# A fused layer on one core: the lower half of a rotated turn one turn later on VectorE, and the first statistics spread from ScalarE's queue

## Chip, cores and metric

One core of one Trainium2 chip. The metric is the device time of one execution in microseconds; the median of three runs of the kernel before is 3475.5 us (3474.69 to 3477.35).

## The reference, cut to what matters

Everything is float32: 2 x 2048 tokens of width 1024, 32 query heads and 8 key/value heads of width 32, and a feed-forward part with 8 low-rank adapters.

```python
xn  = _layernorm(x)                               # (x - mean) / sqrt(var + eps) per token
q, k, v = xn @ Wq.T, xn @ Wk.T, xn @ Wv.T
q, k = q * cos + _rotate_half(q) * sin, k * cos + _rotate_half(k) * sin
attn = softmax(where(causal, q @ k.T * scale, min))
x = x + (attn @ v) @ Wo.T + ffn(xn)               # ffn: base product, bias, the two best adapters
```

The change touches the first line to the third: layer norm, the q, k and v products and the rotation.

## The kernel before

The kernel runs four blocks one after the other, with a barrier of all engines between them: `project_qkv` (layer norm, q, k, v, rotation), `feed_forward`, `attention`, `output`. Float32 products are made of three passes over an upper and a lower half of each operand: the upper half is a rounded copy (ScalarE), the lower half is what the copy leaves out (VectorE subtracts).

`project_qkv` goes over 16 pairs of 128-token tiles (`PAIRS`, m). Each pair has five turns (`TURNS`, j) of 256 output columns: four of q, one of k; and then the value product. For each pair the engines do this:

- VectorE `stats` (L419) takes mean and variance of two tiles, two pairs ahead; GpSimd `rstd_of` (L273) makes the inverse deviation; SyncE `spread_stat` (L183) writes the statistics of 256 tokens to a DRAM row and, when both parts have landed, reads that row back into all 128 partitions (`stat_rows`).
- GpSimd `less_mean` (L279, subtraction at L283) and VectorE `by_rstd` (L428, product at L431) normalise the next pair's transposed activations `xt`, in two halves each. ScalarE `x_hi` (L326) and VectorE `x_lo` (L440) split them into `xt_hi` and `xt_lo`. `xt` has one buffer, the halves have two.
- TensorE `pair` multiplies: 48 matmuls per turn, 48 for the values. It waits for the pair's `xt_hi` and `xt_lo`, and in each turn until the same turn of the pair before has been read from its PSUM bank (`cs_ok`). In pair 0 (`first_products`) it goes weight by weight through all turns, so that these end together.
- VectorE `rotary` (L443) multiplies a finished turn by the cosine and the sine table (L451, L452); GpSimd `rotate` (L292, L293) joins the products to `rot`; ScalarE `f_hi_copy` (L339) makes the upper half `f_hi`, once the stores of two turns before have landed; VectorE `f_lo_sub` (L457) makes the lower half `f_lo`; SyncE `store` (L234) stores both. All these tiles have two buffers, taken in turn. GpSimd's `rotate` waits for the lower half of two turns before (`fl_ok`).

Each engine works through its instructions in the order written. On VectorE (`pair`, L471) it is: statistics, `by_rstd` of the next pair, and then per turn `rotary`, after turn 0 also `x_lo` of the next pair, and `f_lo_sub` of the same turn. On SyncE (`pair`, L241) it is: two tiles of x, `spread_stat`, the four stores of the next pair's activation halves, the load of `xt`, in pair 1 also the eight loads of the feed-forward weights (L255), ten stores of the turns, the value store, the rope table. All transfers of the block are issued by SyncE.

At the start SyncE issues two tiles, weight 0, `xt`, weights 1 and 2, and waits in `spread_stat(0)` (L208); after it come two tiles, the other weights (`STAGED` is 6 of 8) and the rope table. ScalarE rounds weights 0 to 2 (`upper_weights`, L318), then `x_hi(0)`, then the other weights; VectorE follows with `lower_weights` (L416).

Of the kernel before, what the change touches and what calls it, by code (L numbers as in the profile page):

```python
# [22 lines left out]
P = 128  # L23
# [13 lines left out]
PAIRS = TILES // 2  # L37
TURNS = QKH * HD // PAIR
# [33 lines left out]
def by_pairs(eng, count, tile):  # L72

    tile(0, 0)
    tile(1, 1)
    with eng.Fori(1, count // 2 - 1) as i:
        tile(2 * i, 0)
        tile(2 * i + 1, 1)
    tile(count - 2, 0)
    tile(count - 1, 1)  # L80


def before(n, k):

    return isinstance(n, int) and n < k


def wait_alone(eng, sem, value, waited):


    eng.wait_ge(sem, value)
    eng.sem_inc(waited, 1)
# [9 lines left out]
def project_qkv(nc, x, x_cols, wqkv, wb, rope, early, wb_in, q_s, k_s, v_s, xt_s, stat_s):  # L102
    with ExitStack() as ctx:
        s = Scope(nc, ctx, "p1")
        STAGED = KT * WBW // QKVW
# [6 lines left out]
        stat = s.sb("stat", [P, 2, 2], F32)  # L112
        stat_rows = s.sb("stat_rows", [P, PAIR, 2], F32)
# [14 lines left out]
        waited = s.sem("waited")  # L128
# [9 lines left out]
        rstd_ok = s.sem("rstd_ok")  # L138
        stat_out = [s.sem("stat_out0"), s.sem("stat_out1")]
        stat_in = s.sem("stat_in")  # L140
        xc_ok = s.sem("xc_ok")
        xn_ok = s.sem("xn_ok")
# [16 lines left out]
        def stored(m, u, j):  # L159

            return 80 * (m - u) + 32 * ((TURNS * u + j) // 2)
# [4 lines left out]
        def _(sp):  # L166
            def load_x(n, i):
                if not before(n, 2):
                    wait_alone(sp, agg_ok, n - 1, waited)
                sp.dma_start(x_t[:, i, :], x[bass.ds(n * P, P), :]).then_inc(x_in[i], 16)  # L170
# [6 lines left out]
            def load_rope(m):  # L177
                if not before(m, 1):
                    wait_alone(sp, cs_ok, TURNS * m, waited)
                sp.dma_start(cos_sin[:].rearrange("p c t -> p (c t)"), rope[bass.ds(m * P, P), :]  # L180
                             ).then_inc(rope_in, 16)

            def spread_stat(m):  # L183

                for i in range(2):
                    wait_alone(sp, rstd_ok, 2 * m + i + 1, waited)
                    sp.dma_start(stat_s[bass.ds(m, 1), 2 * P * i:2 * P * (i + 1)].rearrange("o (p s) -> (o p) s", s=2),
                                 stat[:, i, :]).then_inc(stat_out[i], 16)
                if not before(m, 1):
                    wait_alone(sp, xn_ok, 2 * m, waited)  # L190
                for i in range(2):
                    wait_alone(sp, stat_out[i], 16 * m + 16, waited)
                sp.dma_start(stat_rows[:].rearrange("p t s -> p (t s)"),
                             stat_s[bass.ds(m, 1), :].rearrange("o c -> (o c)").partition_broadcast(P)
                             ).then_inc(stat_in, 16)

            def load_weights(k):
                if k >= STAGED:
                    sp.wait_ge(w_lo_ok, k - STAGED + 1)
                sp.dma_start(w_nat[:, k % STAGED, :], wqkv[k * P:(k + 1) * P, :]).then_inc(w_in[k], 16)  # L200
# [4 lines left out]
            load_xt(0)  # L205
            load_weights(1)
            load_weights(2)
            spread_stat(0)  # L208
            load_x(2, 0)
            load_x(3, 1)  # L210
            for k in range(3, STAGED):
                load_weights(k)
            load_rope(0)
            for k in range(STAGED, KT):
                load_weights(k)
# [97 lines left out]
        @block.scalar  # L313
        def _(act):
            def upper_weights(k):

                act.wait_ge(w_in[k], 16)
                act.activation(w_hi[:, k, :], w_nat[:, k % STAGED, :], ACT.Copy).then_inc(w_hi_ok, 1)  # L318

            def x_hi(m, u):  # L320
                for half, ks in enumerate(HALVES):
                    act.wait_ge(xn_ok, 2 * m + half + 1)
                    if half == 0 and not before(m, 2):
                        act.wait_ge(vm_ok, m - 1)
                        act.wait_ge(xt_out[u], 32 * (m - u))
                    act.activation(xt_hi[:, u, ks], xt[:, ks], ACT.Copy).then_inc(xh_ok, 1)  # L326

            def v_copy(m, u):
                act.wait_ge(vm_ok, m + 1)
                if not before(m, 1):  # L330
                    act.wait_ge(v_out, 16 * m)
                act.activation(v_t[:], vp[:, u], ACT.Copy).then_inc(v_ok, 1)

            def f_hi_copy(m, u, j):
                at = (u + j) % 2
                act.wait_ge(rot_ok, TURNS * m + j + 1)
                if not (before(m, 1) and j < 2):
                    act.wait_ge(f_out[at], stored(m, u, j))
                act.activation(f_hi[:, at], rot[:, at], ACT.Copy).then_inc(fh_ok, 1)  # L339

            for k in range(3):
                upper_weights(k)
            x_hi(0, 0)
            for k in range(3, KT):
                upper_weights(k)

            def pair(m, u):
                if not isinstance(m, int) or m + 1 < PAIRS:
                    x_hi(m + 1, 1 - u)
                for j in range(TURNS):  # L350
                    f_hi_copy(m, u, j)
                v_copy(m, u)
            by_pairs(act, PAIRS, pair)
# [58 lines left out]
        def _(dve):  # L412
# [6 lines left out]
            def stats(n, i):  # L419
                dve.wait_ge(x_in[i], 8 * (n - i) + 16)  # L420
                for c in range(HID // BANK):
                    dve.bn_stats(bn[:, i, c, :], x_t[:, i, c * BANK:(c + 1) * BANK]).then_inc(bn_ok, 1)
                if not before(n, 2):
                    wait_alone(dve, stat_out[i], 8 * (n - i), waited)
                wait_alone(dve, bn_ok, 2 * n + 2, waited)
                dve.bn_aggr(stat[:, i, :], bn[:, i].rearrange("p c s -> p (c s)")).then_inc(agg_ok, 1)
# [27 lines left out]
            def f_lo_sub(m, u, j):  # L454
                at = (u + j) % 2
                dve.wait_ge(fh_ok, TURNS * m + j + 1)
                dve.tensor_tensor(f_lo[:, at], rot[:, at], f_hi[:, at].bitcast(F32), ALU.subtract).then_inc(fl_ok, 1)  # L457
# [13 lines left out]
            def pair(m, u):  # L471
                known = isinstance(m, int)
                if not known or m + 2 < PAIRS:
                    for i in range(2):
                        stats(2 * m + 4 + i, i)
                if not known or m + 1 < PAIRS:
                    by_rstd(m + 1)
                for j in range(TURNS):
                    rotary(m, u, j)
                    if j == 0 and (not known or m + 1 < PAIRS):  # L480
                        x_lo(m + 1, 1 - u)
                    f_lo_sub(m, u, j)
            by_pairs(dve, PAIRS, pair)

# [1157 lines left out]
```

## Time and profile before

| | |
|---|---|
| median of three runs | 3475.5 us |
| the profiled execution | 3474.79 us |
| its span, first to last instruction | 3473.0 us |
| mean granted TensorE clock | 0.980 |
| busy in the span: PE, PEld, DVE, ACT, POOL | 96%, 70%, 60%, 40%, 60% |
| HBM read, written | 226.27 MB, 146.83 MB |
| `project_qkv`, to the next block's first load | 0 to 636.6 us |

Engines are named PE (TensorE; PEld is its weight load), DVE (VectorE), ACT (ScalarE), POOL (GpSimd), SP (SyncE; SPq are the transfers that it issues). Busy shares are means over blocks with different limits; the block that the change touches is the first fifth of the span, so it is read by itself. In rows of a timeline the bracket gives the idle time ahead of the instruction and what ended it.

### The profile page before, as it was taken

Reading aid. Unit: us, or ns where it says so; the run is one execution under the profiler, and the core shown is the slowest. Engines: PE = TensorE matmul, PEld = TensorE weight load, DVE = VectorE, ACT = ScalarE, POOL = GpSimd, SP = SyncE. Lnnn points to the kernel's source line nnn. Section 1 sums busy time; section 2 is a strip of 40 time slices with the busy share of each in tenths; the row PEclk is TensorE's granted clock in tenths of the full one; section 3 lists DMA queues with packets and bytes.
Section 4 is the critical chain, followed back from the end, with each engine's and each line's share of the span. In section 5 each row is a group of like instructions: output and inputs, shape, how many; then the busy total and the mean of one; then the engine's idle time right before and its main releaser. Section 6 shows DMA issues by size and latency. Waiting matters only on the chain. (4 is left out here: it accounts for less than half of the span.)

```text
span 3473.0 us, 56483 instructions
## 1 busy us (share of the span) xinstructions
PE 3336.4 (96%) x21040; PEld 2439.7 (70%) x21040; DVE 2078.4 (60%) x3883; ACT 1380.7 (40%) x2650; POOL 2082.7 (60%) x771
## 2 busy tenths in 40 slices
PE   6899999799998999999999999999999999979999
PEld 6898999799997555555555555555555555538887
DVE  5455555433223887888787788778788777821111
ACT  2111111100000456666666666666666666650000
POOL 3344344211111489989898998989899998950000
PEclk9899999899998899999999999999999999989999
DMA  7667665444444313321330332133133313026555
GB/s 243 231 200 220 204 201 190 159 145 145 145 145 127 64 25 69 68 46 36 68 68 21 67 68 49 33 68 68 24 64 68 54 28 68 23 85 197 192 192 172
DMA packets 328611, 376.82 MB, mean 108 GB/s; under 512 B 64608, under 2 KB 243168, under 8 KB 326368
## 3 DMA queue, kind: packets, MB, share of 16 engines
q1 hardware_dynamic: 328416, 374.26, 39.1%
q8 instruction: 117, 1.92, 0.2%
q14 instruction: 78, 0.64, 0.1%
HBM read 226.27 MB, written 146.83 MB: 107 GB/s over the span
## 5 line engine op out<-in xcount | busy, mean ns | idle before, releaser
L975 POOL TENSOR_TENSOR p_probs<-p_probs 128x2048 f32<-128x2048 f32 (+3 forms) x474 | 1754.1, 3708 | 227.4 <-PE p_o L1100 174.4
L1157 DVE TENSOR_REDUCE p_mx<-p_sm 128x1 f32<-128x512 f32 (+3 forms) x2240 | 1364.4, 665 | 238.5 <-PE p_sm L1059 208.8
L1004 ACT ACTIVATE p_probs<-p_st 128x512 f32<-128x512 f32 (+1 forms) x2240 | 1168.5, 589 | 545.5 <-PE p_st L1083 328.4
L1059 PE MATMUL p_sm<-p_k_st,p_q_st 96*128 96x512 f32 x1536 | 619.3, 427 | 2.2 <-DVE p_mx L1157 1.1
L1083 PE MATMUL p_st<-p_q_st,p_k_st 98*128 98x512 f32 x1536 | 587.8, 414 | 6.8 <-ACT p_probs L1004 6.8
L1100 PE MATMUL p_o<-p_probs,p_v_st 128*32 128x512 f32 (+3 forms) x5120 | 547.9, 534 | 0.0
L1059 PEld LDWEIGHTS p_sm<-p_k_st,p_q_st 96*128 96x128 f32 x1536 | 287.4, 191 | 241.4 <-DVE p_mx L1157 151.2
L361 PE MATMUL p_qk<-p_xt_hi,p_w_hi 128*128 128x256 f32 x1280 | 367.0, 287 | 70.9 <-DVE p_xt_lo L440 59.5
L1083 PEld LDWEIGHTS p_st<-p_q_st,p_k_st 98*128 98x128 f32 x1536 | 287.4, 191 | 131.7 <-ACT p_probs L1004 64.6
L362 PE MATMUL p_qk<-p_xt_lo,p_w_hi 128*128 128x256 f32 x1280 | 364.8, 285 | 0.0
L363 PE MATMUL p_qk<-p_xt_hi,p_w_lo 128*128 128x256 f32 x1280 | 364.6, 285 | 0.0
L1100 PEld LDWEIGHTS p_o<-p_probs,p_v_st 128*32 128x32 f32 x5120 | 134.1, 109 | 265.7 <-issue 160.1
L1316 POOL TENSOR_TENSOR p_res<-p_x,p_bias 128x1024 f32<-128x1024 f32 x32 | 77.6, 2424 | 381.1 <-DMA rest_rows<-p_res 363.6
L361 PEld LDWEIGHTS p_qk<-p_xt_hi,p_w_hi 128*128 128x128 f32 x1280 | 251.3, 196 | 73.8 <-issue 35.7
L1065 PE MATMUL p_sm<-p_k_st,p_q_st 96*128 96x128 f32 (+3 forms) x1024 | 285.3, 342 | 15.9 <-DMA p_v_st<-v_rows 15.5
L97 PE MATMUL p_acc<-p_wb_hi,p_xt_hi 128*128 128x384 f32 (+1 forms) x768 | 264.3, 344 | 17.2 <-DMA p_ident<-in_ident 17.2
L99 PE MATMUL p_acc<-p_wb_hi,p_xt_lo 128*128 128x384 f32 (+1 forms) x768 | 261.3, 340 | 0.0
L98 PE MATMUL p_acc<-p_wb_lo,p_xt_hi 128*128 128x384 f32 (+1 forms) x768 | 261.3, 340 | 0.0
L363 PEld LDWEIGHTS p_qk<-p_xt_hi,p_w_lo 128*128 128x128 f32 x1280 | 250.8, 196 | 0.0
L362 PEld LDWEIGHTS p_qk<-p_xt_lo,p_w_hi 128*128 128x128 f32 x1280 | 250.5, 196 | 0.0
L292 POOL TENSOR_TENSOR p_rot<-p_by_cos,p_by_sin 128x256 f32<-128x256 f32 x80 | 71.4, 893 | 295.2 <-DVE p_by_sin L452 295.2
L1065 PEld LDWEIGHTS p_sm<-p_k_st,p_q_st 96*128 96x128 f32 x1024 | 183.5, 195 | 73.2 <-DVE p_mx L1157 31.8
(97 smaller groups left out, 4175.1 us busy)
## 6 DMA issues: line engine op xcount, KB each, us to landing
p_q_st<-q_halves SPq DMA_DIRECT2D x384, 128.0 KB, 4.7
p_x<-in_L_attn_hidden_states SPq DMA_DIRECT2D x64, 512.0 KB, 4.0
p_xt<-in_x_cols SPq DMA_DIRECT2D x16, 1024.0 KB, 8.3
xt_halves<-p_xt_hi SPq DMA_DIRECT2D x32, 512.0 KB, 4.8
xt_halves<-p_xt_lo SPq DMA_DIRECT2D x32, 512.0 KB, 5.5
q_halves<-p_f_hi SPq DMA_DIRECT2D x64, 256.0 KB, 2.7
q_halves<-p_f_lo SPq DMA_DIRECT2D x64, 256.0 KB, 2.8
p_xt_hi<-xt_halves SPq DMA_DIRECT2D x32, 512.0 KB, 3.6
```

The lines of the kernel that those rows point to most:

```text
L97: pe.matmul(out, sta_hi, mov_hi, start=first, stop=False)
L98: pe.matmul(out, sta_hi, mov_lo, start=False, stop=False)
L361: pe.matmul(out, w_hi[:, k, cols], xt_hi[:, u, k, :], start=first, stop=False, skip_group_check=True)
L362: pe.matmul(out, w_hi[:, k, cols], xt_lo[:, u, k, :], start=False, stop=False, skip_group_check=True)
L363: return pe.matmul(out, w_lo[:, k, cols], xt_hi[:, u, k, :], start=False, stop=last, skip_group_check=True)
L975: pool.tensor_tensor(total, total, probs[:, place(g, t), :, q0:BANK], ALU.add).then_inc(add_ok, 1)
L1004: act.activation(out, src, ACT.Exp, scale=SM_SCALE).then_inc(p_ok, 1)
L1059: mm = pe.matmul(sm[:, at, :], queries(h0), k_st[u][0:MROW, x * BANK:(x + 1) * BANK], start=True, stop=True)
L1065: pe.matmul(part[:, h, :], queries(h0 + h), k_st[u][0:MROW, k0:k1], start=h == 0, stop=False, skip_group_check=True)
L1083: mm = pe.matmul(st[:, at, :], keys, q_st[u][0:KROWS, c, h0, :], start=True, stop=True)
L1100: mm = pe.matmul(out[h * HD:(h + 1) * HD, q0:BANK], sta, probs[:, place(g, t), h, q0:BANK], start=first, stop=last)
L1157: dve.tensor_reduce(out, src, AX.X, ALU.max).then_inc(piece_used, 1)
```

## The change

On VectorE each lower half of a turn follows the products of the turn after it. That of the last turn follows the next pair's statistics and precedes its `by_rstd`; that of the last pair follows the loop. At the start `spread_stat(0)` leaves SyncE's queue; the same three transfers stand on ScalarE's queue, between the rounding of weight 0 and of weight 1. SyncE issues weights 3 to 5 in their place, ahead of the two tiles.

```diff
-                if not before(m, 1):
-                    wait_alone(sp, xn_ok, 2 * m, waited)
+                wait_alone(sp, xn_ok, 2 * m, waited)
...
             load_weights(1)
             load_weights(2)
-            spread_stat(0)
+            for k in range(3, STAGED):
+                load_weights(k)
             load_x(2, 0)
             load_x(3, 1)
-            for k in range(3, STAGED):
-                load_weights(k)
             load_rope(0)
...
-            for k in range(3):
+            def spread_first_stat():
+
+                for i in range(2):
+                    act.wait_ge(rstd_ok, i + 1)
+                    act.dma_start(stat_s[0:1, 2 * P * i:2 * P * (i + 1)].rearrange("o (p s) -> (o p) s", s=2),
+                                  stat[:, i, :]).then_inc(stat_out[i], 16)
+                for i in range(2):
+                    act.wait_ge(stat_out[i], 16)
+                act.dma_start(stat_rows[:].rearrange("p t s -> p (t s)"),
+                              stat_s[0:1, :].rearrange("o c -> (o c)").partition_broadcast(P)).then_inc(stat_in, 16)
+
+            upper_weights(0)
+            spread_first_stat()
+            for k in range(1, 3):
                 upper_weights(k)
...
+                if not before(m, 1):
+                    f_lo_sub(m - 1, 1 - u, TURNS - 1)
                 if not known or m + 1 < PAIRS:
                     by_rstd(m + 1)
                 for j in range(TURNS):
                     rotary(m, u, j)
-                    if j == 0 and (not known or m + 1 < PAIRS):
+                    if j > 0:
+                        f_lo_sub(m, u, j - 1)
+                    elif not known or m + 1 < PAIRS:
                         x_lo(m + 1, 1 - u)
-                    f_lo_sub(m, u, j)
             by_pairs(dve, PAIRS, pair)
+            f_lo_sub(PAIRS - 1, 1, TURNS - 1)
```

## Rows read from the trace of the kernel before

**Rows 1.** Stretches: length, busy us (instructions) per engine, clock, DMA share, GB/s.

```profile
152.56:624.65 472.09, 446.46 (x3744) 444.17 (x3744) 247.83 (x316) 74.71 (x105) 193.27 (x203) 0.97 0.63 201
299.53:332.46 32.93, 32.93 (x288) 32.73 (x288) 15.79 (x22) 4.84 (x8) 12.45 (x15) 1.00 0.66 210
```

**Rows 2.** Waits, 152 to 625 us: total us, times, longest.

```profile
DVE p_f_lo L457 <- ACT p_f_hi L339: 176.5, 68, 5.5
...
ACT p_f_hi L339 <- DMA q_halves<-p_f_lo: 78.2, 12, 6.8
...
PE p_qk L361 <- DVE p_xt_lo L440: 27.5, 11, 4.1
```

**Rows 3.** Timeline of PE: first matmul of pair 8 (start, us, what, idle before).

```profile
336.53 0.57 PE L361 MATMUL p_qk<-p_xt_hi,p_w_hi 128*128 128x256 f32 x1 [4.07 <-DVE p_xt_lo L440]
```

**Rows 4.** Timeline of DVE, one turn of its loop over the pairs.

```profile
247.49 1.28 DVE L422 BATCH_NORM_STATS2 p_bn<-p_x 128x6 f32<-128x512 f32 x2
...
254.13 4.57 DVE L431 TENSOR_TENSOR p_xt<-p_xt,p_stat_rows 128x1024 f32<-128x1024 f32 x2 [3.51 <-POOL p_xt L283]
...
259.83 2.87 DVE L440 TENSOR_TENSOR p_xt_lo<-p_xt,p_xt_hi 128x1024 fp32r<-128x1024 f32 x2
...
275.18 0.69 DVE L457 TENSOR_TENSOR p_f_lo<-p_rot,p_f_hi 128x512 fp32r<-128x512 f32 x1 [5.14 <-ACT p_f_hi L339]
...
283.45 0.69 DVE L457 TENSOR_TENSOR p_f_lo<-p_rot,p_f_hi 128x512 fp32r<-128x512 f32 x1 [2.21 <-ACT p_f_hi L339]
284.06 1.28 DVE L422 BATCH_NORM_STATS2 p_bn<-p_x 128x6 f32<-128x512 f32 x2
```

**Rows 5.** Timeline of ACT: turn 2's upper half in that turn of the loop.

```profile
274.51 0.63 ACT L339 ACTIVATE p_f_hi<-p_rot 128x512 fp32r<-128x512 f32 x1 [6.40 <-DMA q_halves<-p_f_lo]
```

**Rows 6.** Timeline of SP: the store of turn 0's lower half.

```profile
267.82 0.46 SPq L234 DMA_DIRECT2D q_halves<-p_f_lo  x1
```

**Rows 7.** Stretch of the pair before, from its `x_lo` to its turn 2.

```profile
225.00:237.00 12.00, 10.67 (x80) 10.68 (x80) 4.87 (x7) 1.26 (x2) 4.52 (x6) 0.86 0.96 299
```

**Rows 8.** Timeline of POOL and DVE: a subtraction beside a lower half.

```profile
576.44 5.29 POOL L283 TENSOR_TENSOR p_xt<-p_xt,p_stat_rows 128x1024 f32<-128x1024 f32 x2
...
577.18 2.25 DVE L457 TENSOR_TENSOR p_f_lo<-p_rot,p_f_hi 128x512 fp32r<-128x512 f32 x1 [2.21 <-ACT p_f_hi L339]
```

**Rows 9.** Costliest groups of the page: GpSimd's rotation, mean ns of one after the comma.

```profile
L292 POOL TENSOR_TENSOR p_rot<-p_by_cos,p_by_sin 128x256 f32<-128x256 f32 x80 | 71.4, 893 | 295.2 <-DVE p_by_sin L452 295.2
```

**Rows 10.** Timelines of DVE and SP: the end of the block.

```profile
612.58 0.69 DVE L451 TENSOR_TENSOR p_by_cos<-p_qk,p_cos_sin 128x512 f32<-128x512 f32 x1 [5.79 <-DMA p_cos_sin<-in_rope]
...
633.66 0.44 SPq L237 DMA_DIRECT2D v_rows<-p_v  x1
...
636.62 0.35 SPq L1282 DMA_DIRECT2D p_xt_hi<-xt_halves  x1
```

**Rows 11.** Timelines of PE and DVE: pairs 1 and 2.

```profile
66.42 0.36 PE L361 MATMUL p_qk<-p_xt_hi,p_w_hi 128*128 128x256 f32 x1 [0.84 <-issue]
...
103.40 0.38 PE L361 MATMUL p_qk<-p_xt_hi,p_w_hi 128*128 128x256 f32 x1 [2.83 <-DVE p_xt_lo L440]
...
128.32 0.69 DVE L457 TENSOR_TENSOR p_f_lo<-p_rot,p_f_hi 128x512 fp32r<-128x512 f32 x1 [17.91 <-ACT p_f_hi L339]
...
130.27 0.58 PE L361 MATMUL p_qk<-p_xt_hi,p_w_hi 128*128 128x256 f32 x1 [8.67 <-DVE p_by_sin L452]
```

**Rows 12.** Timelines of SP, POOL and PE: the start.

```profile
7.21 1.78 SPq L187 DMA_DIRECT2D stat_rows<-p_stat  x2
...
15.72 0.34 SPq L193 DMA_DIRECT2D p_stat_rows<-stat_rows  x1
...
20.97 4.70 POOL L283 TENSOR_TENSOR p_xt<-p_xt,p_stat_rows 128x1024 f32<-128x1024 f32 x2 [12.41 <-DMA p_stat_rows<-stat_rows]
...
29.20 0.55 PE L361 MATMUL p_qk<-p_xt_hi,p_w_hi 128*128 128x256 f32 x1 [29.20 <-DVE p_xt_lo L440]
```

**Rows 13.** Stretch at the start, while the first weights load.

```profile
9.00:12.00 3.00, 0.00 (x0) 0.00 (x0) 1.76 (x1) 0.14 (x1) 0.00 (x0) 1.00 1.00 420
```

## Prediction

> **What bounds the kernel now.** I read the stretch table first, then the waits, then the timelines. All edits lie in the first stage, so its end is the question. From the start of pair 3 to the end of pair 15 the stage takes 472.09 us, and TensorE is busy for 446.46 of them, at a mean granted clock of 0.97 [rows 1]. One pair without a gap is 288 matmuls in 32.93 us at clock 1.00 [rows 1], so thirteen pairs need 13 x 32.93 = 428.1 us: 44.0 us are gaps and stretches at the lower clock. The waits name the releaser: TensorE waits 27.5 us in 11 gaps for the lower half of the next pair's activations, `xt_lo`, from VectorE, while VectorE itself waits 176.5 us for ScalarE's upper halves [rows 2]. The gaps stand at the pairs' starts, as the 4.07 us at 336.53 [rows 3].
>
> So VectorE's loop is late although the engine is half idle. One turn of that loop, statistics to statistics, runs from 247.49 to 284.06, 36.57 us [rows 4], against TensorE's 32.93. Inside it: statistics, a wait of 3.51 us for GpSimd's subtraction, `by_rstd` from 254.13, the first rotary, `x_lo` from 259.83 to 262.70 (15.21 us after the start), and then five turns in which VectorE makes two products and waits for GpSimd and ScalarE before it can subtract. These waits are 5.14 us in turn 2 and 2.21 us in turn 4 [rows 4]; turns 1 and 3 are like turn 4. Turn 2's wait is different: ScalarE stands 6.40 us for a store, that of turn 0's lower half, because only two buffers exist [rows 5]. SyncE issues that store at 267.82 [rows 6], by the code behind four stores of activation halves and the load of `xt`, and in the like stretch of the pair before the DMA engines are 96% busy for 12 us [rows 7]. This one wait is transfer time and does not go away by reordering VectorE.
>
> **The change, VectorE's order.** No instruction is added: 80 lower halves before and after. Each is moved behind the next turn's two products (turns 0 to 3), and turn 4's behind the next pair's statistics. New length of VectorE's loop, if TensorE never held it up:
> - start to the end of `x_lo`: 15.21 us as now [rows 4]. Turn 4's lower half (0.69 us) goes between the statistics and `by_rstd`, into the 3.51 us that VectorE waits there for GpSimd. If that cover were gone, it would cost 0.69 us per pair.
> - from the end of `x_lo` to the start of turn 2's lower half: 275.18 - 262.70 = 12.48 us, kept, since a store's landing sets it. The products of turns 1 to 3 (1.2 us each) and two lower halves fit inside: 3.6 + 1.4 = 5.0 us. SyncE's queue keeps its order, and the stores of turn 1 are not issued later than now.
> - turn 2's lower half 0.69, turn 4's products 1.2, turn 3's lower half 0.69: 2.6 us. Turn 3's upper half is ready by then, if turn 1's store lands within about 3 us of turn 0's.
> - a new overlap: the lower half now starts just as GpSimd starts a rotation. While GpSimd subtracts, a lower half took 2.25 us instead of 0.69 [rows 8], so 1.56 us more is the upper bound, 0 the lower one. GpSimd's instruction here is a rotation, 0.89 us on average [rows 9], so I take 0.5 us, once (in turns 0 to 2 the wait for the store covers it).
>
> Sum: 15.2 + 12.5 + 2.6 + 0.5 = 30.8 us (30.3 to 31.9), below 32.93. TensorE would then set the pace of the pairs and VectorE run ahead until TensorE's products hold it, with `xt_lo` some 20 us early. Of the wait for the rope table: it is stored behind turn 4's lower half on SyncE, which now ends 3.9 us into the loop, and is needed 11.2 us in. The similar wait after pair 14 was 5.79 us for the stores, the value store and the load together [rows 10], so 7.3 us are enough, and nothing is charged.
>
> Against this change speaks a rule of the Trainium skill, page "SBUF — State Buffer", section "Who interferes with whom": a VectorE instruction with two SBUF inputs and a GpSimd instruction that reads SBUF exclude each other for a whole instruction. By it each lower half can wait one rotation, 0.9 us, and the loop would be 31.2 us instead of 30.8; the 2.25 us row agrees with a blocked instruction rather than a shared port.
>
> **The first pairs.** Pair 1 starts at 66.42, pair 2 at 103.40 [rows 11]. Pair 1's loop keeps the long wait: the FFN weights stand ahead of the stores on SyncE, and the lower half of turn 2 starts at 128.32, 25.2 us after `x_lo`, after a wait of 17.91 us, which makes TensorE stop for 8.67 us at turn 3 of pair 2 [rows 11]. After the change, with the start 1 us earlier (below): pair 1 at 65.4, `x_lo` for pair 2 at 65.3 + 30.8 = 96.1, so pair 2 starts when TensorE is free, 98.4. Turn 2's lower half of pair 1 then comes at 96.1 + 25.2 = 121.3, turn 4's products end at 123.2. Turn 3 has its bank early now; turn 4 of pair 2 would start at 98.4 + 4 x 5.49 = 120.4 and waits 2.8 us. VectorE's next loop starts at about 124.3, `x_lo` for pair 3 ends at 139.5. Pair 3 starts at 140.5, allowing 1 us for the clock, against 152.56: 12.1 us gained, the 1 us of the start among them. Nothing moves the FFN weights' loads themselves.
>
> **Pairs 3 to 15.** 13 x 32.93 + 12 x 0.1 for the seams + 2.5 for one stretch at the lower clock = 431.8 us instead of 472.1: 40.3 us gained.
>
> **The end of the stage.** Now VectorE lags by a pair, so after TensorE's end at 624.65 [rows 1] it still rotates; the last value store is issued at 633.66 and the next stage's first load at 636.62 [rows 10], 12.0 us after TensorE. With VectorE level, TensorE's last values need a copy (0.6), an issue (0.2 later) and the same 2.96 us: 3.8 us. Gain 8.2 us. The one exposed lower half of the last turn falls within the value pass of 5.5 us.
>
> **The first statistics.** Now SyncE issues both stores of statistics from 7.21 to 8.99, and the broadcast at 15.72; GpSimd starts at 20.97 and TensorE at 29.20 [rows 12]. The DMA engines are full meanwhile, at 420 GB/s [rows 13]: the 1 KB stores land behind the weights queued before. Moved to ScalarE, they are issued after its first weights, at 9.0 to 9.9, and SyncE fills the DMA engines with three weights, two tiles and the rope table more. No row shows a transfer on a second queue, so bounds: if they land at once, 15.72 - 9.9 = 5.8 us earlier; if they wait for all that was issued, 3.67 MB at 420 GB/s = 8.7 us later, and the broadcast behind one more weight 1.9 us: 10.6 us. ScalarE's second and third weights, queued behind its wait, are needed only after `x_lo`, 8 us past the broadcast, and cost nothing. I take a gain of 1 us: the stores leave later but need no longer stand behind the queue, and the broadcast shares the engines where it had them alone. The skill, page "DMA: Bandwidth & Descriptors", section "Queues, rings and completion order", has SyncE and ScalarE on separate rings, served in turn by the packet. That is why the late end of these bounds gets a small chance only; by that rule a stat store waits for one packet of weights and the gain would be about 1 us too.
>
> **Sum.** 12.1 + 40.3 + 8.2 = 60.6 us. The profiled execution took 3474.8 us, 1.8 us around its span of 3473.0; the later stages run as they do, since they begin from the same barrier with the same work. 3474.8 - 60.6 = 3414.2; the median of the runs shown lies 0.7 us higher, so 3414.9, say **3415 us**.
>
> **Rivals.** (A) VectorE stays the bound: the stores, now closer together, land later, and the 12.5 us grow. It decides from 2.1 us more (32.93 - 30.8) on; at 3.3 us more, 12 pairs lose 1.2 us each: 3429 us. For it: DMA engines 96% busy in that stretch. Against it: over the stage they are busy for 63% [rows 1]. (B) The start stands behind SyncE's queue, 11.6 us worse than my value: 3427 us. For it: the row of 420 GB/s. (C) Slower: turn 4's lower half now stands ahead of `by_rstd`, and so of `x_lo`. Its upper half waits for turn 2's store. From 2.7 us late (end later than 254.13 - 247.49 = 6.6 us into the loop) each us adds one to the loop; slower than before begins at 8.5 us. With pair 1's wait of 17.91 us in every pair the lower half ends 21.7 us in, the loop is 30.8 + 15.1 = 45.9 us, 9.3 above 36.6, and 12 pairs give 3475 + 112 - 20 = 3567 us. Against it: 6.8 us is the longest such wait in the 12 from pair 3 on [rows 2], and this store follows the burst. (D) The gaps have another cause that hides behind `xt_lo`, and only start and tail move within 0.2%: 3474 us. Against it: every one of the 11 gaps names `xt_lo`.
>
> **Chances and range.** Forecast 0.72 (own range 3403 to 3422), A 0.15, B 0.09, C 0.02, D 0.02. Faster by over 0.2% (7 us, about what a measurement of this kernel can tell from none) in the forecast, A and B: 0.96; within it, D: 0.02; slower, C: 0.02. The range takes in the early end of the start (5.8 us instead of 1: 3410), less lost in the first pairs, and A and B: 3403 to 3434.
>
> **What would show it.** Right: VectorE's waits for ScalarE's upper halves fall below 60 us; TensorE's gaps at pairs 4 to 15 go, pair to pair 33 us; the next stage's first load at about 576 us; the first matmul between 24 and 30 us. Wrong: gaps at pairs' starts that still name `xt_lo` (A), a first matmul near 40 us (B), VectorE waiting ahead of `by_rstd` for turn 4's upper half (C).

## Result and the profile after

The changed kernel takes **3420.28 us** (median of 4 runs, 3418.38 to 3422.11), the kernel before 3476.04 (4 runs): a ratio of 0.984, interval 0.9823 to 0.9857. The forecast was 3415 in a range of 3403 to 3434. The profiled execution took 3419.92 us, its span 3418.1, its mean granted clock 0.986. Laid beside the steps of the prediction, in spans:

| stretch | before | after | gained | forecast |
|---|---|---|---|---|
| start to the first matmul | 29.20 | 31.89 | -2.69 | 1.0 |
| first matmul to the start of pair 3 | 123.36 | 111.32 | 12.04 | 11.1 |
| start of pair 3 to TensorE's end | 472.09 | 434.02 | 38.07 | 40.3 |
| TensorE's end to the next block's first load | 11.97 | 3.34 | 8.63 | 8.2 |
| everything behind that | 2836.38 | 2837.53 | -1.15 | 0 |
| span | 3473.0 | 3418.1 | 54.9 | 60.6 |

The last stretch but one is read from three rows: TensorE's end below, the value store and the next block's first load. The 1.15 us of the last line are less than the scatter of the runs.

Stretch from pair 3's start to TensorE's end, columns as in [rows 1]:

```profile
143.21:577.23 434.02, 434.02 (x3744) 433.82 (x3744) 262.35 (x322) 76.15 (x107) 217.83 (x207) 1.00 0.70 223
```

TensorE is busy for the whole stretch at granted clock 1.00, where [rows 1] have 446.46 of 472.09 at 0.97. The waits of the same stretch (total us, times, longest), as in [rows 2]:

```profile
ACT p_f_hi L337 <- DMA q_halves<-p_f_lo: 123.6, 25, 10.3
...
DVE p_f_lo L468 <- ACT p_f_hi L337: 98.5, 27, 8.4
...
PE p_qk L372 <- DVE p_xt_lo L451: 3.5, 1, 3.5
```

TensorE's waits for `xt_lo` were 27.5 us in 11 gaps [rows 2]. One is left, and it is the first row of the stretch, pair 3's own start. VectorE's waits for upper halves are nearly halved, and they now lie in one place per pair, turn 2. One turn of VectorE's loop, for [rows 4] (start, us, what, idle before):

```profile
127.45 1.28 DVE L433 BATCH_NORM_STATS2 p_bn<-p_x 128x6 f32<-128x512 f32 x2
...
130.51 0.69 DVE L468 TENSOR_TENSOR p_f_lo<-p_rot,p_f_hi 128x512 fp32r<-128x512 f32 x1
...
134.38 4.59 DVE L442 TENSOR_TENSOR p_xt<-p_xt,p_stat_rows 128x1024 f32<-128x1024 f32 x2 [3.18 <-POOL p_xt L281]
...
140.09 2.87 DVE L451 TENSOR_TENSOR p_xt_lo<-p_xt,p_xt_hi 128x1024 fp32r<-128x1024 f32 x2
...
146.82 1.27 DVE L468 TENSOR_TENSOR p_f_lo<-p_rot,p_f_hi 128x512 fp32r<-128x512 f32 x1
...
157.09 0.69 DVE L468 TENSOR_TENSOR p_f_lo<-p_rot,p_f_hi 128x512 fp32r<-128x512 f32 x1 [7.80 <-ACT p_f_hi L337]
...
158.89 0.68 DVE L468 TENSOR_TENSOR p_f_lo<-p_rot,p_f_hi 128x512 fp32r<-128x512 f32 x1
159.49 1.28 DVE L433 BATCH_NORM_STATS2 p_bn<-p_x 128x6 f32<-128x512 f32 x2
```

The loop takes 159.49 - 127.45 = 32.04 us; the ends of `x_lo` lie 31.9 us apart in the mean from 143.0 to 494.3 (11 loops). Turn 4's lower half, at 130.51, stands in VectorE's wait for GpSimd and costs this engine next to nothing: `x_lo` ends 15.51 us into the loop, before 15.21. The new order has one long wait where the old one had a wait per turn. From `x_lo`'s end at 142.96 to turn 2's lower half it is 14.13 us, before 12.48 [rows 4]. SyncE's queue shows why:

```profile
131.29 0.37 SPq L232 DMA_DIRECT2D k_halves<-p_f_lo  x1
...
134.53 1.06 SPq L187 DMA_DIRECT2D stat_rows<-p_stat  x2
...
141.01 0.35 SPq L192 DMA_DIRECT2D p_stat_rows<-stat_rows  x1
...
143.35 3.41 SPq L223 DMA_DIRECT2D xt_halves<-p_xt_lo  x2
...
149.76 0.45 SPq L232 DMA_DIRECT2D q_halves<-p_f_lo  x1
```

The store of turn 4's lower half (131.29) has moved into the next loop with its half; the value store, the rope table, two tiles and the statistics queue up behind it. So the statistics are stored at 134.53 only, their broadcast is issued at 141.01, the activation halves after that, and turn 0's lower half at 149.76: 6.8 us behind `x_lo`'s end, where it was 5.12 before [rows 4, 6]. From the broadcast on nothing has changed: to turn 2's lower half it is 16.08 us here and 16.11 in the kernel before, where the broadcast is issued at 259.07. What is late is the broadcast: it is issued 1.95 us ahead of `x_lo`'s end, before 3.63. SyncE's own waits (143 to 480 us) have a line that the same stretch of the kernel before lacks:

```profile
SPq L92 <- DMA stat_rows<-p_stat: 15.7, 15, 2.3
```

The end of the block, for [rows 10]: TensorE's end at 577.23, then the last value store and the next block's first load:

```profile
577.95 0.37 SPq L235 DMA_DIRECT2D v_rows<-p_v  x1
...
580.57 0.35 SPq L1297 DMA_DIRECT2D p_xt_hi<-xt_halves  x1
```

The first pairs, for [rows 11]. Pair 1 still has the long wait behind the feed-forward weights, and TensorE still stops twice for it, 3.94 us at turn 4 of pair 2 and 3.47 us ahead of pair 3:

```profile
125.04 0.69 DVE L468 TENSOR_TENSOR p_f_lo<-p_rot,p_f_hi 128x512 fp32r<-128x512 f32 x1 [20.30 <-ACT p_f_hi L337]
...
126.99 0.58 PE L372 MATMUL p_qk<-p_xt_hi,p_w_hi 128*128 128x256 f32 x1 [3.94 <-DVE p_by_sin L463]
...
143.21 0.38 PE L372 MATMUL p_qk<-p_xt_hi,p_w_hi 128*128 128x256 f32 x1 [3.47 <-DVE p_xt_lo L451]
```

And the start, for [rows 12]: the three transfers on ScalarE's queue, then who waits for them:

```profile
7.79 1.44 ACTq L343 DMA_DIRECT2D stat_rows<-p_stat  x2
...
17.19 0.36 ACTq L347 DMA_DIRECT2D p_stat_rows<-stat_rows  x1
...
23.66 4.70 POOL L281 TENSOR_TENSOR p_xt<-p_xt,p_stat_rows 128x1024 f32<-128x1024 f32 x2 [14.79 <-DMA p_stat_rows<-stat_rows]
...
31.89 0.55 PE L372 MATMUL p_qk<-p_xt_hi,p_w_hi 128*128 128x256 f32 x1 [31.89 <-DVE p_xt_lo L451]
```

The stores are issued by 9.23 and landed at 17.19 (before: by 8.99, 15.72). The broadcast takes 23.66 - 17.19 = 6.47 us (before 5.25). Both ends are later, so the first matmul is.

### The profile page after: what moved, and what is told of

Read it like the earlier page. It is cut to its first block and busy times, and to the rows that moved or that the text cites. A ratio compares the mean times of both kernels' runs of the same rounds, so it can differ in the third digit from the quotient of the medians.

```text
span 3418.1 us, 56486 instructions
## 1 busy us (share of the span) xinstructions
PE 3319.6 (97%) x21040; PEld 2425.0 (71%) x21040; DVE 2087.6 (61%) x3883; ACT 1380.5 (40%) x2650; POOL 2109.9 (62%) x771
## 5 line engine op out<-in xcount | busy, mean ns | idle before, releaser
L372 PE MATMUL p_qk<-p_xt_hi,p_w_hi 128*128 128x256 f32 x1280 | 358.9, 280 | 40.0 <-DVE p_xt_lo L451 35.4
L372 PEld LDWEIGHTS p_qk<-p_xt_hi,p_w_hi 128*128 128x128 f32 x1280 | 244.9, 191 | 40.5 <-ACT p_xt_hi L324 31.9
L373 PEld LDWEIGHTS p_qk<-p_xt_lo,p_w_hi 128*128 128x128 f32 x1280 | 242.4, 189 | 0.0
L374 PEld LDWEIGHTS p_qk<-p_xt_hi,p_w_lo 128*128 128x128 f32 x1280 | 242.3, 189 | 0.0
L290 POOL TENSOR_TENSOR p_rot<-p_by_cos,p_by_sin 128x256 f32<-128x256 f32 x80 | 80.1, 1001 | 244.9 <-DVE p_by_sin L463 244.9
```

The costliest lines, as they stand in the source:

```text
L372: pe.matmul(out, w_hi[:, k, cols], xt_hi[:, u, k, :], start=first, stop=False, skip_group_check=True)
L373: pe.matmul(out, w_hi[:, k, cols], xt_lo[:, u, k, :], start=False, stop=False, skip_group_check=True)
L374: return pe.matmul(out, w_lo[:, k, cols], xt_hi[:, u, k, :], start=False, stop=last, skip_group_check=True)
```

## Experiments

### The two halves of the change apart

`e1_order_only` is the changed kernel with the start of the kernel before; `e2_start_only` is the kernel before with the new start.

```diff
# e1, against the changed kernel
-            for k in range(3, STAGED):
-                load_weights(k)
+            spread_stat(0)
             load_x(2, 0)
             load_x(3, 1)
+            for k in range(3, STAGED):
+                load_weights(k)
...
-            upper_weights(0)
-            spread_first_stat()
-            for k in range(1, 3):
+            for k in range(3):
                 upper_weights(k)
```

> VectorE's new order with the start of the kernel before (the first statistics on SyncE's queue). Theory: the order alone makes the whole gain and the new start costs 2.7 us (first matmul at 31.9 us instead of 29.2), so the first matmul is back at 29.2 us and the time is 3420.3 - 2.7 = 3417.6 us. Rival: the early weights and tiles pay later on, in pairs 0 to 3; then the first matmul is back at 29.2 us but the time is 3420 us or more.

> The new start alone, VectorE's order as before. Theory: the start is 2.7 us later and nothing hides it, since TensorE waits for VectorE's loop right after: 3476.0 + 2.7 = 3478.7 us, gaps at every pair's start as before (27 us for xt_lo from pair 3 on). Rival: the first pairs hide it (their loop waits for transfers): 3476 us.

Measured: e1 3417.99 us (ratio to before 0.983, 0.9817 to 0.9844), e2 3476.08 (1.0003, 0.9994 to 1.0012). **All of the gain comes from VectorE's order.** For the start the times show no difference; the profile does: in e2 the first matmul comes at 31.95 (before 29.20), pair 3 starts at 154.76 (before 152.56). By pair 15 that is made up: it starts at 590.57 in both. In e1 the first matmul comes at 29.47, 2.4 us before the changed kernel's, but pair 3 at 142.19, only 1.0 us before. The rest is given back in pair 0, where TensorE goes from the lower to the upper of its two levels (1.2 and 2.4 GHz; matmuls 213 ns apart, then about 115) 5.6 us after the first matmul in e1, 2.9 us after it in the changed kernel. The last 1.0 us goes in pair 3, which takes 35.35 us in e1 and 34.38 in the changed kernel, at granted clocks of 0.92 and 0.95. TensorE ends the block at 577.19 in e1 and at 577.23 in the changed kernel.

### Why the start came later

Theories: (a) the stores and the broadcast share the DMA engines with what SyncE now issues ahead; (b) ScalarE's queue itself is slow for them. `e4_hold_weights` keeps SyncE's later loads back until the statistics are in; `e8_stat_first` is e1 with the statistics on SyncE ahead of weights 1 and 2, which are issued between the stores and the wait for them.

```diff
# e4
             load_weights(2)
+            sp.wait_ge(stat_in, 16)
             for k in range(3, STAGED):
# e8
             load_xt(0)
-            load_weights(1)
-            load_weights(2)
             spread_stat(0)
# e8, in spread_stat
+                if before(m, 1):
+                    load_weights(1)
+                    load_weights(2)
                 for i in range(2):
                     wait_alone(sp, stat_out[i], 16 * m + 16, waited)
```

> The changed kernel, but SyncE issues weights 3 to 7, tiles 2 and 3 and the rope table only once the broadcast statistics have landed. Theory (the transfers of the statistics share the DMA engines with the loads that SyncE now issues without a pause): the stores land at 15 to 16 us instead of 17.2, the broadcast needs about 5.2 us instead of 6.5, the first matmul is at 29 to 29.7 us and the time about 3418 us. Rival (ScalarE's queue itself is slower or later, whatever else is under way): the broadcast still lands at 23 us or later and the first matmul is at 31 to 32 us, 3420 us.

> VectorE's new order; SyncE spreads the first statistics itself, with weights 1 and 2 issued between the stores of the statistics and the wait for them, not ahead of them. Theory (a queue serves its transfers in order, so what stands ahead of the 1 KB stores sets when they land): the stores land at 11 to 12 us, the broadcast behind weights 1 and 2 at 16 to 18 us, the first matmul at 25 to 27 us, 3417.6 - 3.5 = about 3414 us. Rival (the stores' landing is a latency of its own, not the queue): they land at 15 to 16 us as before, the first matmul at 29 us, 3418 us.

Measured: 3417.63 us (0.9831, 0.9818 to 0.9845) and 3418.25 (0.9834, 0.982 to 0.9847). Neither can be told from e1 by its time. Profile of e4, timeline at the start:

```profile
16.30 0.35 ACTq L348 DMA_DIRECT2D p_stat_rows<-stat_rows  x1
...
18.21 3.43 DVE L428 TENSOR_TENSOR p_w_lo<-p_early,p_w_hi 128x1536 fp32r<-128x1536 f32 x2 [7.09 <-ACT p_w_hi L317]
...
19.88 6.32 POOL L282 TENSOR_TENSOR p_xt<-p_xt,p_stat_rows 128x1024 f32<-128x1024 f32 x2 [11.03 <-DMA p_stat_rows<-stat_rows]
...
29.73 0.55 PE L373 MATMUL p_qk<-p_xt_hi,p_w_hi 128*128 128x256 f32 x1 [29.73 <-DVE p_xt_lo L452]
```

With nothing beside it the broadcast takes 3.6 us instead of 6.47: theory (a) holds for the broadcast. For the stores it explains little: they land at 16.30 instead of 17.19, though the DMA engines run at 0.42 of their time from 12 to 15 us in e4 and at 1.14 in the changed kernel, as these two stretches show (first the changed kernel, then e4):

```profile
12.00:15.00 3.00, 0.00 (x0) 0.00 (x0) 0.00 (x0) 0.00 (x0) 0.00 (x0) 1.00 1.14 373
```

```profile
12.00:15.00 3.00, 0.00 (x0) 0.00 (x0) 0.00 (x0) 0.00 (x0) 0.00 (x0) 1.00 0.42 154
```

In e8 the same stores, on SyncE's queue and ahead of the two weights, are issued by 9.18 and landed at 13.22. So from issue to landing it is 6.7 us on SyncE's queue (before) and 7.1 on ScalarE's (e4) where weights 1 and 2 were issued ahead, and 4.0 where they were not (e8): with these two weights ahead, ScalarE's queue brought the stores in no sooner. The transfers of the changed kernel show how the two queues share. First weight 5, issued at 4.81, and the stores, each with KB and the median us from issue to landing; then the packets of both queues from 11.4 to 14.6 us (q1 is SyncE's, q10 ScalarE's):

```profile
p_early<-in_wqkv SPq DMA_DIRECT2D x1, 768.0 KB, 15.8
...
stat_rows<-p_stat ACTq DMA_DIRECT2D x2, 1.0 KB, 7.6
```

```profile
q1 hardware_dynamic: 237, 1.30, 108.4%
q10 hardware_dynamic: 233, 0.00, 4.1%
```

Weight 5 lands at 20.6 us, behind the stores, which were issued 3 to 4 us after it: **on a queue of their own the stores do pass transfers issued earlier, but packet by packet.** The two stores of 1 KB are more than 230 small packets, and in this stretch about one of them is served for each packet of SyncE's queue. A second part of their time is no transfer at all. In e4 no packet runs from 14 to 16 us, and the wait for the stores still ends at 16.30 only:

```profile
DMA packets 0, 0.00 MB, mean 0 GB/s; under 512 B 0, under 2 KB 0, under 8 KB 0
```

Yet neither e4 nor e8 has the first matmul where the earlier statistics alone would put it, since the lower halves of the weights now fall into the subtraction. In e4 VectorE's two (3.43 us) run beside GpSimd's subtraction, which takes 6.32 us instead of 4.70, because ScalarE rounds weights 1 and 2 behind its wait only. In e8 weights 1 and 2 arrive later, and it is the same collision (6.34 us); its broadcast, with these weights beside it, takes 6.3 us from 13.22. So e8's first matmul comes at 29.36, not at the 25 to 27 expected.

### What the last turn's move costs and saves

`e3_last_turn_at_home` leaves the last turn's lower half in its own pair.

```diff
-                if not before(m, 1):
-                    f_lo_sub(m - 1, 1 - u, TURNS - 1)
...
                         x_lo(m + 1, 1 - u)
+                f_lo_sub(m, u, TURNS - 1)
             by_pairs(dve, PAIRS, pair)
-            f_lo_sub(PAIRS - 1, 1, TURNS - 1)
```

> The changed kernel, but the last turn's lower half stays in its own pair, right behind the lower half of turn 3, so that VectorE waits there for GpSimd's rotation and ScalarE's copy of the last turn. Theory (VectorE's loop, 32.0 us where it runs unhindered, lies only 1.3 us below TensorE's 33.3): the loop grows by 2.7 us to 34.8 us, VectorE is the bound again by 1.4 us per pair, pair 3 starts about 3 us later, the time is about 3420 + 19 = 3439 us, and gaps that wait for xt_lo come back at pairs 4 to 15. Rival (VectorE has much room, TensorE sets the pace in any case): 3420 to 3423 us without gaps.

Measured: 3423.63 us (0.9848, 0.9833 to 0.9863), far less of a loss than the 3439 that the loop's sum gave. Timeline of SyncE and VectorE in e3, the same loop as above:

```profile
144.23 0.35 SPq L192 DMA_DIRECT2D p_stat_rows<-stat_rows  x1
...
144.99 2.87 DVE L451 TENSOR_TENSOR p_xt_lo<-p_xt,p_xt_hi 128x1024 fp32r<-128x1024 f32 x2
...
160.26 0.69 DVE L468 TENSOR_TENSOR p_f_lo<-p_rot,p_f_hi 128x512 fp32r<-128x512 f32 x1 [6.09 <-ACT p_f_hi L337]
...
164.98 0.69 DVE L468 TENSOR_TENSOR p_f_lo<-p_rot,p_f_hi 128x512 fp32r<-128x512 f32 x1 [2.23 <-ACT p_f_hi L337]
```

`x_lo` ends at 147.86 and turn 2's lower half starts 12.40 us later: with turn 4's stores back in their own pair the 12.48 of before return, and SyncE's wait for the statistics is gone. In exchange VectorE waits 2.23 us at turn 4. The loop is 32.9 us. So moving the last turn takes 2.9 us of waiting and work out of the end of VectorE's loop (5.33 us from turn 2's lower half on in e3, 2.40 in the changed kernel) and gives 1.7 back on SyncE and 0.3 ahead of `x_lo`'s end. A loop of 32.9 is still under TensorE's pace of 33.3 (below), and TensorE has no gap from pair 4 on. The one wait of its stage is pair 3's start, at 148.10:

```profile
PE p_qk L372 <- DVE p_xt_lo L451: 7.4, 1, 7.4
```

### Is VectorE's loop what set the pace?

If so, a longer loop must bring the gaps back, from TensorE's own pace on and no earlier. `e5_loop_longer_2` and `e6_loop_longer_6` add one or three statistics instructions per tile, two or six per pair, of about 0.64 us each; their results go to a tile of 24 bytes per partition that nobody reads.

```diff
+        pad = s.sb("pad", [P, 6], F32)
         xt = s.sb("xt", [P, KT, PAIR], F32)
...
                 dve.wait_ge(x_in[i], 8 * (n - i) + 16)
+                for d in range(0 if before(n, 4) else 3):
+                    if d or not before(n, 5):
+                        wait_alone(dve, pad_ok, 3 * (n - 4) + d, waited)
+                    dve.bn_stats(pad[:], x_t[:, i, 0:BANK]).then_inc(pad_ok, 1)
```

> The changed kernel with 2 more statistics instructions per pair on VectorE (about 0.75 us each with their wait), to spare memory. Theory (loop 32.0 us, TensorE 33.3): the loop is 33.5 us, about even with TensorE; pair 3 starts 3 us later, 3422 to 3427 us. Rival (VectorE is still the bound everywhere): 14 x 1.5 = 21 us more, 3441 us. Rival (much room): 3420 us.

> The same with 6 more instructions per pair, 4.5 us. Theory: the loop is 36.5 us, 3.2 us over TensorE; pair 3 starts 9 us later and 12 pairs lose 3.2 us each: about 3466 us, with gaps at every pair's start. Rival (much room): 3420 to 3430 us. Rival (VectorE already the bound): 14 x 4.5 = 63 us more, 3483 us.

Measured: e5 3435.73 us (0.9887, 0.9872 to 0.9902), over the 3422 to 3427 expected; e6 3472.61 (0.9991, 0.9981 to 1.0), where about 3466 was expected. In e6 the loop is 37.0 us (`x_lo`'s ends 155.4 to 562.5 over 11 loops), and the whole gain is gone. TensorE's waits of e6 in the stage, and one of the gaps, which stands where [rows 3] has its own:

```profile
PE p_qk L374 <- DVE p_xt_lo L457: 25.3, 10, 6.7
```

```profile
342.00 0.57 PE L374 MATMUL p_qk<-p_xt_hi,p_w_hi 128*128 128x256 f32 x1 [4.62 <-DVE p_xt_lo L457]
```

The gaps of the kernel before are back with a loop of its length: **the loop's length sets the gaps.** The time of e6 holds a second thing, the spare tile's place in memory, which alone costs 10.5 us (e11 below); against e11 the longer loop costs 41.8 us. e5 has a loop of 33.3 us and from pair 3 on a single gap, at pair 3's start, and yet takes 15 us more than the changed kernel. That did not fit the loop; TensorE needed 34.0 us for every pair from pair 4 on without waiting once. The two next runs are about that.

### A tile that nobody uses

`e11_layout_only` is the changed kernel with the 24 bytes and without the instructions. `e12_longer_aligned` is e5 with 64 bytes instead of 24.

```diff
# e11
+        pad = s.sb("pad", [P, 6], F32)
         xt = s.sb("xt", [P, KT, PAIR], F32)
# e12, against e5
-        pad = s.sb("pad", [P, 6], F32)
+        pad = s.sb("pad", [P, 16], F32)
```

> The changed kernel with the 24 spare bytes per partition of the run with 2 more instructions, but not its instructions. Theory (the place of the tiles in memory sets TensorE's matmul pitch, 118.3 ns in all pairs there, 113.3 and 117.8 ns in turn in the changed kernel): pairs of 34.0 us throughout, 3420.3 + 14 x 0.7 = about 3430 us. Rival (the pitch there came from the longer loop): 113.3 and 117.8 ns in turn, 3420 us.

> The run with 2 more statistics instructions per pair, with 64 spare bytes per partition instead of 24. Theory (layout sets the pitch; 64 bytes keep the tiles where the changed kernel's pitch holds): pitches of 113.3 and 117.8 ns in turn, no gap from pair 4 on since the loop of 33.3 us is even with TensorE, pair 3 about 3.5 us later: about 3424 us. Rival (the longer loop itself makes the pitch 118.3 ns): 3435 us again.

Measured: e11 3430.8 us (0.9873, 0.9858 to 0.9888), e12 3443.4 (0.9907, 0.9892 to 0.9923). Stretches of one pair each: two pairs of the changed kernel, then one of e11 and one of e12:

```profile
244.23:278.13 33.90, 33.90 (x290) 33.90 (x290) 21.11 (x27) 5.77 (x8) 18.37 (x19) 1.00 0.73 229
278.13:310.77 32.64, 32.64 (x291) 32.64 (x290) 20.45 (x25) 5.77 (x8) 16.89 (x16) 1.00 0.81 251
```

```profile
246.60:280.60 34.00, 34.00 (x291) 34.00 (x290) 21.28 (x27) 5.77 (x8) 18.58 (x19) 1.00 0.77 233
```

```profile
254.50:289.05 34.55, 34.55 (x291) 34.55 (x290) 22.07 (x28) 5.76 (x8) 17.66 (x18) 1.00 0.72 221
```

All at granted clock 1.00, with no gap. The changed kernel's pairs alternate between 33.9 and 32.65 us, with e11's 24 bytes every pair takes 34.0, with e12's 64 bytes 34.55. So 24 unused bytes cost 10.5 us, and they, not the two statistics instructions, are most of e5's loss: e5 is 4.9 us over e11, e6 41.8 us over it. That 64 bytes would bring the faster pace back (the expected 3424) was wrong. Why the place of the tiles changes TensorE's pace was not found.

### What is left in the first pairs

`e7_late_ffn_weights` takes the feed-forward weights out of the way of pair 1's stores: three, three and two of them follow the stores of pairs 12, 13 and 14.

```diff
-                if known and m == 1:
-                    sp.wait_ge(w_lo_ok, KT)
-                    for k in range(KT):
-                        sp.dma_start(early[:, k, :], wb[k * P:(k + 1) * P, :]).then_inc(wb_in[k], 16)
                 store(m, u)
+                if known and PAIRS - 4 <= m < PAIRS - 1:
+                    if m == PAIRS - 4:
+                        sp.wait_ge(w_lo_ok, KT)
+                    for k in range(3 * (m - PAIRS + 4), min(KT, 3 * (m - PAIRS + 4) + 3)):
+                        sp.dma_start(early[:, k, :], wb[k * P:(k + 1) * P, :]).then_inc(wb_in[k], 16)
```

> The changed kernel with the eight loads of the feed-forward weights moved from pair 1 to pairs 12, 13 and 14 (3, 3 and 2 of them, behind the stores of the turns). Theory (in pair 1 these 4.75 MB stand ahead of the turns' stores, VectorE waits 20.3 us there, and this makes TensorE's last two gaps of 3.9 and 3.5 us): pair 3 starts at about 134 us instead of 143.2, no gap is left after the first pair, and the time is 3420.3 - 9 = 3411 us. Rival (the transfers cost the same wherever they stand): gaps at pairs 13 to 15 or a later first load of the feed-forward block, 3418 us or more.

Measured: 3411.32 us (0.9815, 0.9801 to 0.9828), as expected. The stretch from pair 1's start to TensorE's end is one piece of work:

```profile
68.75:568.97 500.22, 500.22 (x4320) 500.01 (x4320) 305.10 (x372) 87.53 (x123) 251.13 (x239) 1.00 0.74 232
```

The two gaps of the first pairs, with 3.4 us at the lower clock behind each, were the burst of weights on SyncE, as the prediction's step on the first pairs had it.

### Versions from what was learned

`e9_order_late_weights` is e1 with e7's move. `e10_hold_round_first` is e7 with e4's hold, and ScalarE rounds weights 1 and 2 while it would wait for the stores, so that their lower halves are over before the subtraction:

```diff
                     act.dma_start(stat_s[0:1, 2 * P * i:2 * P * (i + 1)].rearrange("o (p s) -> (o p) s", s=2),
                                   stat[:, i, :]).then_inc(stat_out[i], 16)
+                for k in range(1, 3):
+                    upper_weights(k)
                 for i in range(2):
                     act.wait_ge(stat_out[i], 16)
```

> VectorE's new order with the start of the kernel before and the feed-forward weights loaded in pairs 12 to 14. Theory: the new start costs 1 to 2.5 us (pair 3 started 1.0 us earlier with the old one), so 3411.3 - 1.5 = about 3410 us. Rival: the start makes no difference once pair 1 does not wait for the feed-forward weights, 3411 us; both lie within what the rounds can tell, the first matmul (29.3 against 32 us) decides.

> The changed kernel with late feed-forward weights; ScalarE rounds weights 1 and 2 between the stores of the statistics and the wait for them, and SyncE issues weights 3 to 7 once the broadcast has landed. Theory (the broadcast needs 3.5 us on free DMA engines, and GpSimd's subtraction is not held up by VectorE's lower weights): broadcast landed at 20 us, by_rstd at 22.3, first matmul at 28 to 28.5 us, 3411.3 - 2.5 = about 3409 us. Rival (what is late at the start is something behind the broadcast): first matmul at 29.5 us or later.

Measured: e9 3407.53 us (0.9809, 0.9796 to 0.9823), e10 **3405.41** (0.9798, 0.9784 to 0.9811), the lowest median of all, 15 us under the changed kernel and 69 under the one before; the intervals of e9 and e10 overlap, as do those of e9 and e7 (0.9801 to 0.9828), so the times do not settle what the old start is worth. The first matmul comes at 29.95 in e9 and 32.29 in e7. The start of e10:

```profile
15.46 0.36 ACTq L351 DMA_DIRECT2D p_stat_rows<-stat_rows  x1
...
19.78 4.70 POOL L283 TENSOR_TENSOR p_xt<-p_xt,p_stat_rows 128x1024 f32<-128x1024 f32 x2 [10.97 <-DMA p_stat_rows<-stat_rows]
...
28.01 0.55 PE L374 MATMUL p_qk<-p_xt_hi,p_w_hi 128*128 128x256 f32 x1 [28.01 <-DVE p_xt_lo L453]
```

The subtraction is back at 4.70 us and the first matmul, at 28.01, is 1.2 us ahead of the kernel before. So ScalarE's queue can serve the first statistics, if nothing is sent beside the broadcast and the weights are rounded ahead of the wait. By the end of the block nothing is left of that lead: TensorE ends at 564.91 in e10 and at 564.60 in e9. In e10 the matmuls come closer together only 5.0 us after the first one, in e9 after 2.9, and pairs 1 to 15 take 500.23 us against 498.96, as eight of e10's are of the slower kind and seven of e9's.

## Why the prediction was right in its main step, and where it was off

**VectorE bounds the pairs, and the new order takes it under TensorE.** Right, and shown from both sides: with the new order alone the gain is there (e1), with the loop made 37.0 us long again it is gone (e6). 32.04 us were measured where the sum gave 30.8: 0.3 more to `x_lo`'s end, 1.65 more from there to turn 2, and 2.4 instead of 3.1 behind it (157.09 to 159.49).

**Failed: "SyncE's queue keeps its order, and the stores of turn 1 are not issued later than now."** The 12.48 us from `x_lo` to turn 2 were carried over as fixed by a store's landing; they became 14.13. The order was kept, but turn 4's store entered it 3.9 us into the next loop, and six transfers stand behind it ahead of the broadcast, the statistics' two stores among them, with the wait for their landing. The prediction followed that store to the rope table alone, not to what comes before turn 0's own store. e3 shows the term: 12.40 without the move. Rival A had this mechanism with 2.1 us as its point; 1.65 came, so it cost no gap. That was close: the loop's 32.04 us stay 0.9 under the 32.93 that the prediction gave TensorE. The same wait explains the sign to look for that missed: VectorE waits 98.5 us for upper halves, not under 60. While TensorE sets the pace, such a wait is slack and says nothing of the time.

**The overlap with GpSimd** was sized at 0.5 us. A lower half that starts with a rotation takes 1.27 us instead of 0.69 (146.82 above), 0.58 more, and GpSimd's rotation beside it:

```profile
146.81 0.73 POOL L290 TENSOR_TENSOR p_rot<-p_by_cos,p_by_sin 128x256 f32<-128x256 f32 x1 [0.69 <-DVE p_by_sin L463]
147.49 1.19 POOL L291 TENSOR_TENSOR p_rot<-p_by_cos,p_by_sin 128x256 f32<-128x256 f32 x1
```

The lower half starts 0.01 us after the first rotation, ends 0.55 us after that one's end, and the second rotation, issued meanwhile, takes 1.19 us. They follow one another. That is what the Trainium skill says on its page "SBUF — State Buffer", section "Who interferes with whom", for a VectorE instruction with two SBUF inputs beside a GpSimd one that reads SBUF: the first has the port for its whole length. Here the trace agrees. But the 0.5 us were charged to the end of the loop, where the lower halves take 0.69 and 0.68 us; this longer one lies under the wait for the store.

**Mis-sized: 32.93 us per pair.** It was read from one pair, as if all were alike. Matmuls came at two levels at the same granted clock, 113.3 and 117.8 ns apart, alternating from pair to pair, 33.3 us in the mean. Twelve pairs behind pair 3 at that mean and pair 3 itself with its stretch at the lower clock (34.38) make the 434.02: 2.2 us over the forecast's 431.8. The trace of the kernel before has a slower pair too, pair 11, without a gap and at granted clock 1.00:

```profile
445.91:480.09 34.18, 34.18 (x288) 33.98 (x288) 17.12 (x24) 5.77 (x8) 12.58 (x16) 1.00 0.64 202
```

**Failed: "I take a gain of 1 us" at the start.** 2.69 us were lost: the stores landed 1.47 us later and the broadcast took 1.22 us longer, as it shared the engines with SyncE's loads (3.6 us without them, e4). The bounds held it (a gain of 5.8 to a loss of 10.6), the sign was wrong, and the first matmul, at 31.89, lies outside the 24 to 30 us named as what would show the forecast right. The prediction names the sharing for the broadcast and has no term for it; nor did the broadcast have the engines alone before, with SyncE's loads issued right behind it (5.25 us against 3.6). A rule stood behind that step, from the Trainium skill, page "DMA: Bandwidth & Descriptors", section "Queues, rings and completion order": SyncE and ScalarE have separate rings, served in turn by the packet. The trace agrees with the turns: 233 packets of ScalarE's queue beside 237 of SyncE's, and weight 5 landing behind the stores. What the prediction made of it fails, that a store waits for one packet of weights: a store is many packets, each with a turn of its own, and the two together needed 8.0 us (9.23 to 17.19).

**The first pairs.** A gain of 11.1 us was forecast behind the first matmul, 12.04 came. Pair 2 was to wait 2.8 us at turn 4 and waited 3.94, and TensorE stopped for 3.47 us ahead of pair 3. Pair 3 came at 143.21 instead of 140.5, which is the later start: 3.7 us at the first matmul, less 1.6 by which pair 0 was shorter (35.65 us to pair 1's start, 37.22 before, as the clock rose earlier), and 0.6 more in pairs 1 and 2.

**The tail** was right: 8.63 us gained against 8.2, the next block's first load 3.34 us after TensorE's end against 3.8.

In the sum the errors are 2.7 (start and first pairs), 2.2 (pairs 3 to 15), -0.4 (tail) and 1.15 (behind the block): 5.7 of 60.6 us.

## What to carry to other kernels

When an instruction moves to a later place, its transfers move too: follow each of them down the issuing queue to everything that stands behind it, and not only to the first reader. When the loop of one engine is longer than the bounding engine's work, a reordering pays until the two lengths cross, so take the bound's own time from several units, not from one. A transfer on a queue of its own still takes turns with what the other queues have sent; hold those back for it, put the work that would wait behind it ahead of the wait, and look at the end of the stage whether the lead is still there.

## What the runs showed of the hardware that was not expected

- TensorE's pace at granted clock 1.00 is not one number: 113.3 and 117.8 ns per matmul of 128x128 by 256, alternating by pair (32.65 and 33.93 us) in the changed kernel, e1, e3, e7, e9 and e10, and by weight inside pair 0 (4.09 and 4.25 us for 36 matmuls). Which pairs are the fast ones differs: the odd ones in the changed kernel, the even ones in e7, so it is not the buffer alone.
- Where tiles lie changes it: 24 unused bytes ahead of the later tiles make all pairs slow (118.1 ns, +10.5 us in 3420), 64 bytes slower still (120.0 ns). The cause stays open.
- TensorE goes to its upper level, as the matmuls' distance shows, 6.2 us (before), 5.6 (e1), 2.9 (the changed kernel), 2.8 (e4) or 5.3 us (e8) after the first matmul. Up to 3.4 us at half speed, 1.7 us of work, decide whether an earlier first matmul is worth what it promises.
